# V's weights in two halves, ten tiles of V ahead of K, and the second half's Q groups earlier

## What was changed

V's weights are laid out in two halves of 256 features, so that the first two of their four transfers hold the first half. Tiles 0 to 3 are projected to the first half one after the other, and then to the second half. The second tile of x is asked for when one of the four transfers is in, the third when two are; the last two transfers of V's weights wait for the second tile of x, and K's for four to seven normalized tiles instead of one to four. Moments are taken right ahead of each tile's normalization instead of one tile ahead. K's groups come after V of tiles 9, 11 and 13. The filler of pair 0 is laid out over 14 steps with its first Q group in the first two; Q groups of the second chunk move into pairs 1 and 2, and pairs 19 and 20 have one each instead of two; the norms move from a pair's head to a few steps into it in pairs without a part of the memory term, with the PSUM bank of a group chosen to suit. The second layer norm's square root moves from pair 18 to pair 17. The diff, cut to its core:

```diff
...
-LN2_STEPS = {18: (9, 11, 13, 15), 19: (2, 8, 9, 11, 13, 15), 20: (2, 8, 9, 11, 13, 15)}
+LN2_STEPS = {18: (3, 8, 9, 11, 13), 19: (3, 8, 9, 11, 13), 20: (2, 3, 8, 9, 11, 13)}
 LN2_AT = {16 * P + k: c for c, (P, k) in enumerate((P, k) for P, ks in LN2_STEPS.items() for k in ks)}
-Q1_AT = {3: (0,), 5: (1,), 8: (2,), 11: (3,), 14: (4, 5), 15: (6,), 16: (7, 8), 17: (9, 10), 18: (11,), 19: (12, 13),
-         20: (14, 15)}
+Q1_AT = {1: (0,), 2: (1,), 3: (2,), 5: (3,), 8: (4,), 11: (5,), 14: (6, 7), 15: (8,), 16: (9, 10), 17: (11, 12),
+         18: (13,), 19: (14,), 20: (15,)}
...
-def pair_groups(P):
+def parts_of(groups):
+    return [(g, c) for g in groups for c in range(group_size(g))]
...
+def pair_parts(P):
...
-    before = Q1_AT.get(P - 1, ())
     norms = [("qn", P + 1, 0)] if 1 <= P <= 14 else [("kn", 15)] if P == 0 else []
-    norms += [("qn", j, 1) for j in before[-1:]]
+    norms += [("qn", j, 1) for j in Q1_AT.get(P - 1, ())[-1:]]
+    js = Q1_AT.get(P, ())
     if P >= F_FROM:
         f = ffn_groups(0)[at:at + 4]
-        return norms + md + f[0:1] + mf[0:2] + f[1:3] + mf[2:4] + f[3:4]
-    js = Q1_AT.get(P, ())
-    small = [("qn", js[0], 1)] if len(js) == 2 else []
-    big = [("q", P + 2, 0)] if P < 14 else []
-    if P == 0:
-        big = [("q", 1, 0)] + big
-        small = [("qn", 1, 0)]
-    big += [("q", j, 1) for j in js]
-    if len(big) == 1:
-        return norms + md + big + mf + ls
-    return norms + md + big[:1] + mf[0:2] + big[1:] + small + mf[2:4] + ls
+        groups = md + f[0:1] + mf[0:2] + f[1:3] + mf[2:4] + f[3:4]
+    elif P == 0:
+        return parts_of(norms + [("q", 1, 0), ("q", 2, 0), ("qn", 1, 0)])
+    else:
+        big = [("q", P + 2, 0)] if P < 14 else []
+        big += [("q", j, 1) for j in js]
+        small = [("qn", js[0], 1)] if len(js) == 2 else []
+        groups = md + big[:1] + mf[0:2] + ls + big[1:] + small + mf[2:4]
+    parts = parts_of(groups)
+    n = len(parts)
+    if P in MEM_AT or P in ELU_AT:
+        return parts_of(norms) + parts
+    for at, norm in reversed(list(zip((3, 7), norms))):
+        parts.insert(at * n // 16, (norm, 0))
+    return parts
...
-KN_AT = {i: (i - 6,) for i in range(6, 14)}
-KN_AT.update({14: (8, 9), 15: (10, 11)})
-SQUARE_AT = {i: (i - 6,) for i in range(6, 14)}
-SQUARE_AT.update({14: (8, 9), 15: (10, 11)})
-PRO_KN = [("kn", m) for m in range(12)]
-POST = [("k", 3, 0), ("k", 3, 1), ("k", 3, 2), ("q", 0, 0), ("kn", 12), ("kn", 13), ("k", 3, 3), ("kn", 14), ("qn", 0, 0)]
-Q_FIRST = POST[3:4]
-PAIRS = [pair_groups(P) for P in range(32)]
+KN_AT = {11: (0, 1), 12: (2, 3), 13: (4, 5), 14: (6, 7), 15: (8, 9)}
+SQUARE_AT = KN_AT
+MAX_AT = {13: (0, 1), 14: (2, 3), 15: (4, 5)}
+PRO_KN = [("kn", m) for m in range(10)]
+POST = [("kn", 10), ("kn", 11), ("k", 3, 0), ("k", 3, 1), ("k", 3, 2), ("q", 0, 0), ("kn", 12), ("kn", 13),
+        ("k", 3, 3), ("kn", 14), ("qn", 0, 0)]
+Q_FIRST = [("q", 0, 0)]
+PARTS = [pair_parts(P) for P in range(32)]
+PAIRS = [[g for g, c in p if c == group_size(g) - 1] for p in PARTS]
 FFN = [ffn_groups(0), ffn_groups(1)]
...
-def steps_of(groups):
-    parts = [(g, c) for g in groups for c in range(group_size(g))]
+def steps_of(parts):
...
-FILL = [steps_of(p) for p in PAIRS]
+FILL = [steps_of(p) for p in PARTS]
+FILL[0] = ([PARTS[0][0:8], PARTS[0][8:17]] + [PARTS[0][17 + k * 17 // 12:17 + (k + 1) * 17 // 12] for k in range(12)]
+           + [[], []])
...
+BANK = {}
+BEHIND = {}
+_last = [None, None]
+for _g, _c in (parts_of(PRO_KN + [g for g in POST if g[0] in ("kn", "qn")]) + [x for p in PARTS for x in p]
+               + parts_of(FFN_ORDER)):
+    if _c == 0:
+        _open = [b for b in range(2) if _last[b] and _last[b][1] < group_size(_last[b][0]) - 1]
+        _b = 1 - _open[0] if _open else min(range(2), key=lambda b: -1 if _last[b] is None else GI[_last[b][0]])
+        BANK[_g] = _b
+        BEHIND[_g] = _last[_b][0] if _last[_b] else None
+        _last[_b] = [_g, 0]
+    else:
+        _last[BANK[_g]][1] = _c
...
+K_AFTER = {9: 0, 11: 1, 13: 2}
 KV = []
     KV.append(("v", _i))
-    if _i % 4 == 0 and _i > 0:
-        KV += [("k", _i // 4 - 1, kc) for kc in range(4)]
+    if _i in K_AFTER:
+        KV += [("k", K_AFTER[_i], kc) for kc in range(4)]
 KV += [g for g in POST if g[0] in ("k", "q")]
...
         lnq = [lnown[:, 0:16, :], lnown[:, 16:32, :], lnoth[:, 0:16, :], lnoth[:, 16:32, :]]
-        wv = q1
+        wv = q1[:].rearrange("p a t -> p (a t)").rearrange("p (h c f) -> p h c f", h=2, f=256)
         wk = fused[:].rearrange("p a t -> p (a t)").rearrange("p (j f) -> p j f", f=2048)
...
+            def project_v_half(i, h):
+                if h == 0:
+                    t.wait_ge(S["trev"], 2 * i + 2)
+                for c in range(16):
+                    if i == 0 and c % 8 == 0:
+                        t.wait_ge(S["wv%d" % (2 * h + c // 8)], 16)
+                    ins = t.matmul(sbank[KVI["v", i]][:, 256 * h:256 * h + 256], lnq[0][:, c, i * 128:(i + 1) * 128],
+                                   wv[:, h, c, :], start=(c == 0), stop=(c == 15))
+                if h == 1:
+                    ins.then_inc(S["kv"], 1)
...
                 t.wait_ge(S["trev"], 2 * i + 2)
-                if gi >= 4:
-                    t.wait_ge(S["kvfree"], gi - 3)
+                t.wait_ge(S["kvfree"], gi - 3)
                 for c in range(16):
-                    if i == 0 and c % 4 == 0:
-                        t.wait_ge(S["wv%d" % (c // 4)], 16)
                     ins = t.matmul(sbank[gi % 4][:], lnq[i // 4][:, c, (i % 4) * 128:(i % 4 + 1) * 128],
-                                   wv[:, c, :], start=(c == 0), stop=(c == 15))
+                                   wv[:, :, c, :], start=(c == 0), stop=(c == 15))
                 ins.then_inc(S["kv"], 1)
...
             t.wait_ge(S["eye"], 16)
-            transposes(0)
-            project_v(0)
-            transposes(1)
-            for i in range(1, 16):
+            for i in range(4):
+                transposes(i)
+                project_v_half(i, 0)
+            for i in range(4):
+                project_v_half(i, 1)
+            transposes(4)
+            for i in range(4, 16):
                 if i < 15:
...
                     group(("kn", m))
-                if i % 4 == 0:
+                if i in K_AFTER:
                     for kc in range(4):
-                        project_k(i // 4 - 1, kc)
+                        project_k(K_AFTER[i], kc)
             for key in POST:
...
                             op0=ALU.mult, op1=ALU.add).then_inc(S["csu"], 1)
-            moments(1)
-            normalize(1)
-            moments(2)
-            for i in range(2, 16):
-                if i < 15:
-                    moments(i + 1)
+            for i in range(1, 16):
+                moments(i)
                 normalize(i)
-                if i >= 8:
-                    evacuate(("kn", i - 8))
+                for m in MAX_AT.get(i, ()):
+                    evacuate(("kn", m))
                 for m in SQUARE_AT.get(i, ()):
                     k_square(m)
+            evacuate(("kn", 6))
+            evacuate(("kn", 7))
+            k_square(10)
+            k_square(11)
             evacuate(("kn", 8))
...
                         elu_max(elu, k - 10)
-                    if P == LS_AT + 1 and k == 8:
+                    if P == LS_AT and k == 13:
                         ln2_scale(0)
...
         def run_act(a):
-            a.wait_ge(S["mw"], 16)
-            a.activation(wcol[:, 0:1], mw_s[:], AF.Sigmoid).then_inc(S["wcol"], 1)
...
                     a.wait_ge(S["ffree"], GI[GATES[at - 1]] + 1)
-                a.activation(th[:], fbank[GI[key] % 2][:], AF.Tanh,
+                a.activation(th[:], fbank[BANK[key]][:], AF.Tanh,
                              scale=sg_s[:, 16 * qt + it:16 * qt + it + 1]).then_inc(S["th"], 1)
...
             root(0)
+            a.wait_ge(S["mw"], 16)
+            a.activation(wcol[:, 0:1], mw_s[:], AF.Sigmoid).then_inc(S["wcol"], 1)
+            a.activation(stat[:, 1, 6:7], epsc[:], AF.Sqrt)
             for i in range(16):
-                if i < 15:
+                if i == 4:
+                    for i4 in range(4):
+                        kv_out(("v", i4))
+                if 0 < i < 15:
                     root(i + 1)
                 tile_out(i)
-                if i > 0:
+                if i == 0:
+                    root(1)
+                if i > 4:
                     kv_out(("v", i - 1))
-                    if (i - 1) % 4 == 0 and i > 1:
+                    if i - 1 in K_AFTER:
                         for kc in range(4):
-                            kv_out(("k", (i - 1) // 4 - 1, kc))
+                            kv_out(("k", K_AFTER[i - 1], kc))
             kv_out(("v", 15))
...
                             gate_tanh(key)
-                    if P == LS_AT + 1 and k == 3:
+                    if P == LS_AT and k == 11:
                         a.wait_ge(S["var2"], 1)
...
```

(33 more changed lines are left out.)

## What the kernel has to compute

```python
def layer(x):
    h = layernorm(x)
    q, k, v = h @ Wq.T, h @ Wk.T, h @ Wv.T            # 2048 -> 2048, 512, 512
    # 4 query groups x 8 heads of 64; K and V have 8 heads
    probs = softmax(q_h @ k_h.T / 8)
    a_dot = probs @ v_h
    s = elu(q)                                         # per group of 512
    a_mem = (s @ memory) / (s @ memory_norm)
    w = sigmoid(memory_weight)
    x = x + a_dot * (1 - w) + a_mem * w
    h = layernorm(x)
    gate = silu((h @ w_gate) * s_gate)                 # int8 weights, 2048 -> 8192
    return x + ((gate * ((h @ w_up) * s_up)) @ w_down) * s_down
```

## The kernel as it stood

| | before |
|---|---|
| time, median of 3 runs | 2154.11 us (2153.87 to 2157.55) |
| profiled execution, its own time | 2154.99 us |
| its span on the slowest core | 2153.2 us |
| TensorE busy | 2062.7 us (96%) |
| VectorE busy | 804.8 us (37%) |
| ScalarE busy | 786.4 us (37%) |
| GpSimd busy | 505.9 us (23%) |
| chain that ended last, by engine | PE 85%, DVE 6%, ACT 4%, issue 3%, DMA 2% |

### Its profile

One profiled execution on the slowest core, in us unless ns is written; L12 is line 12 of the kernel. 1 busy time (PEld: TensorE's weight loads), 2 busy tenths in 40 slices (PEclk: granted clock), 3 DMA queues, 4 the chain that ended last, 5 costly groups with the idle time before them and its releaser, 6 DMA issues.

```text
span 2153.2 us, 30094 instructions; the slowest of 8 cores (2138.8 to 2153.2 us)
## 1 busy us (share of the span) xinstructions
PE 2062.7 (96%) x9688; PEld 855.9 (40%) x9688; DVE 804.8 (37%) x1338; ACT 786.4 (37%) x1276; POOL 505.9 (23%) x656
## 2 busy tenths in 40 slices
PE   3898999999999999999999999999999999999999
PEld 1443222223223333334444444444444444444444
DVE  5542456576686344353352122222222222222222
ACT  2334989999887777670100100000100100000100
POOL 0000216445422534444111111111111111111111
PEclk9999999999999999999999999999999999999999
DMA  8533211122213222223444444456444444444446
GB/s 201 155 85 95 37 33 30 30 40 70 50 30 118 69 79 79 69 79 139 146 151 152 156 147 156 150 178 208 149 157 149 154 153 151 156 149 155 151 153 195
DMA packets 73555, 258.65 MB, mean 120 GB/s; under 512 B 8512, under 2 KB 8768, under 8 KB 71360
## 3 DMA queue, kind: packets, MB, share of 16 engines
q0 software_dynamic: 61344, 222.98, 34.2%
q1 hardware_dynamic: 12064, 33.76, 4.5%
HBM read 169.29 MB, written 8.39 MB: 83 GB/s over the span
## 4 chain that ended last, share of the span: by engine, by line
PE 85%; DVE 6%; ACT 4%; issue 3%; DMA 2%; DVEq 0%; ACTq 0%; POOL 0%; SPq 0%; POOLq 0%
PE pf L339 66%; PE pav L368 9%; PE ps L357 6%; ACT et L734 3%; PE ps L284 3%; PE ps L274 2%; DMA ring<-x 1%; DMA q<-wvt 1%; DVE bst L433 1%; DVE rm L503 1%; DVE qm L499 1%; DVE q L491 0%; PE pav L262 0%; DVE et L447 0%; DVE bias_s L472 0%
## 5 line engine op out<-in xcount | busy, mean ns | idle before, releaser
L339 PE MATMUL pf<-q,ring 128*128 128x512 bf16 x4096 | 897.6, 380 | 4.3 <-DVE q L595 2.6
L734 ACT ACTIVATE et<-ps,bias_s 128x512 bf16<-128x512 f32 x1024 | 621.5, 706 | 125.4 <-PE ps L359 119.6
L339 PEld LDWEIGHTS pf<-q,ring 128*128 128x128 bf16 x4096 | 399.7, 98 | 492.1 <-issue 13.5
L702 ACT ACTIVATE th<-pf,sg_s 128x512 f32<-128x512 f32 x128 | 88.1, 688 | 1038.0 <-PE pf L339 1037.9
L770 POOL DMA_DIRECT2D ring<-wf x384 | 204.6, 533 | 1072.8 <-PE pf L339 1055.1
L339 PE MATMUL pf<-fused,ring 128*128 128x512 bf16 x2048 | 447.3, 379 | 0.3 <-DVE tm L510 0.3
L339 PEld LDWEIGHTS pf<-fused,ring 128*128 128x128 bf16 x2048 | 200.0, 98 | 242.9 <-issue 2.4
L368 PE MATMUL pav<-et,v_tm 128*128 128x512 bf16 x1024 | 285.5, 381 | 4.1 <-DVE fused L550 3.3
L525 DVE SCALAR_TENSOR_TENSOR sqb<-th,pf 128x512 bf16<-128x512 f32 x128 | 88.0, 687 | 432.8 <-ACT th L702 432.6
L357 PE MATMUL ps<-q,k_fm 64*128 64x512 bf16 x512 | 185.5, 385 | 23.9 <-ACT et L734 22.9
L532 DVE SCALAR_TENSOR_TENSOR fused<-pf,su_s,sqb 128x512 bf16<-128x512 f32 x128 | 96.1, 750 | 275.0 <-PE pf L339 274.6
(11 more groups left out here) (103 smaller groups left out, 1077.0 us busy)
## 6 DMA issues: line engine op xcount, KB each, us to landing
ring<-wf POOLq DMA_DIRECT2D x384, 512.0 KB, 3.4
ring<-wqt POOLq DMA_DIRECT2D x32, 512.0 KB, 5.2
ring<-x SPq DMA_DIRECT2D x11, 1024.0 KB, 8.9
q<-x SPq DMA_DIRECT2D x5, 1024.0 KB, 6.2
x1a<-xt SPq DMA_DIRECT2D x1, 4096.0 KB, 15.9
x1b<-xt SPq DMA_DIRECT2D x2, 2048.0 KB, 9.7
yt<-x1a SPq DMA_DIRECT2D x16, 256.0 KB, 4.1
yt<-x1b SPq DMA_DIRECT2D x16, 256.0 KB, 4.0
```

The lines of the kernel that those rows point to most:

```text
L339: ins = t.matmul(bank, w, rhs, start=(c == 0), stop=(c == n - 1))
L702: a.activation(th[:], fbank[GI[key] % 2][:], AF.Tanh, scale=sg_s[:, 16 * qt + it:16 * qt + it + 1]).then_inc(S["th"], 1)
L734: a.activation(et[:, (2 * n + s) % 10, :], sbank[2 * (n % 2) + s][:], AF.Exp, bias=bias_s[:, 2 * P + s:2 * P + s + 1], scale=0.125).then_i ...
```

## On the chip

The kernel now needs 0.96% less time.

The ratio of the changed kernel to the one before is 0.9904 (95% interval 0.988 to 0.9928): 2154.43 us before (median), so about 2134 us after, 20.7 us less. The span of the profiled execution fell from 2153.2 to 2133.6 us.

The account below looks back on a forecast made before the run. The prediction took the kernel before the pairs as bound first by its loads, then by TensorE. Saving 13 us by K's end and about 5 us in the pairs gave 2136 us, range 2127 to 2147.

Parts of the forecast that it names:

- 13 from the prologue: Prologue, up to K's end: K ends near 171 us instead of 184, 13 us saved.
- 5 from the pairs: Pairs: the second pair's bias wait gone and norms moved off pair heads, together about 5 us.
- the order of the moments: Prologue, VectorE: moments no longer run one tile ahead of the normalization; no size of its own given.
- half of V's weights being enough to begin: Prologue, start of V: work can begin with half of V's weights; no size of its own given.
- K's place: Prologue: K's weights after four tiles, ten V tiles before K, which begins at about 81 us; no separate size.
- 4.0 us a MB: Prologue loads: 15 MB fetched by 59.7 us gives this rate, so 19 MB are in at about 76 us.
- 4.9 us more: Prologue: time from a tile's landing to its transposes, as for the seventh tile; puts K's beginning at 81 us.
- the mis-sized sum of 90 us: Prologue after 81 us: rest of V (7 x 3.45), K (4 x 13.81), transposes, Q and K's norms, about 90 us.
- the wait of the second pair's exponentials for their bias: Start of the pairs: the second pair's 2.8 us wait for its bias should go.
- The moved Q groups: Pairs 1 and 2, with both engines full, lose what pairs 19 and 20 give back: nothing net.
- The norms a few steps into a pair: Perhaps ten pairs: norms a few steps in rather than at the head take some tenths of a us off each.
- The risk that was named: Split V loses its lead to colliding transfers, moved groups cost 3.5 us each: about 2160 us; chance of slower 0.05.

## Looking back

### Why the total was right and its parts were not

The kernel became 20.7 us faster (ratio 0.9904, 0.988 to 0.9928). The prediction said 2136 us, 18 us of gain: 13 from the prologue and 5 from the pairs. Measured up to the end of pair 21, on the slowest core of each kernel, it was 7.7 from the prologue and 12.0 from the pairs; in the median of the eight cores, about 5 and 12.7. Two errors cancelled: that the total came out was luck.

The causes, each by taking one part of the change back: in the prologue above all VectorE's order of work (K ended 9.0 us later without it); in the pairs the layout of pair 0's filler (4.4 us) and the earlier second layer norm (3.7 us).

**The main cause in the prologue is VectorE's order, not the place of K.** The prediction named the order of the moments among four things, beside half of V's weights being enough to begin, K's weights coming late and ten V tiles ahead of K; it worked out the gain from the transfers alone, with K beginning when 19 MB are in. With K's groups and weights put back to their former places, K ended at 176.60 us against 176.17 and the time was the same (ratio 0.9906 against 0.9904): K's place, which the prediction counted on, gave nothing. With the moments put back one tile ahead of the normalization, K ended at 185.18 us and the kernel took 2144.4 to 2144.5 us: 9.0 us, more than the whole gain of the prologue. With V's weights whole, K ended at 179.76 us and the kernel took 2137 to 2139 us: the halves are worth 3.6 us. The two don't add up to 7.7 us; each was measured with all the rest in place. What the order would give to the kernel before by itself was not run, nor was the new order of x's and V's transfers taken back by itself: its share stays open.

VectorE's timeline before shows the mechanism (start, length, line; in brackets the idle time before and its releaser; L433 are a tile's moments, L447 its normalization):

```profile
49.22 2.47 DVE L433 BATCH_NORM_STATS2 bst<-q 128x6 f32<-128x512 f32 x4
52.45 1.34 DVE L447 TENSOR_SCALAR et<-ring,stat 128x2048 bf16<-128x2048 f32 x1
59.81 2.47 DVE L433 BATCH_NORM_STATS2 bst<-ring 128x6 f32<-128x512 f32 x4 [6.01 <-DMA ring<-x]
63.05 1.34 DVE L447 TENSOR_SCALAR et<-q,stat 128x2048 bf16<-128x2048 f32 x1
```

Tile 5, counted from 0, had its moments at 49.22 us and was normalized at 63.05, because the moments of tile 6 stood between and tile 6 landed at 59.7. So work one tile ahead made a tile wait for the transfer behind its own; and since a staging buffer is refilled only after its normalization, the wait held back the next transfer too (tile 5's normalization ended at 64.40 us, and the transfer of tile 8 into its buffer was asked for at 64.46). In the changed kernel (L480 and L494) the two follow each other:

```profile
26.21 2.46 DVE L480 BATCH_NORM_STATS2 bst<-q 128x6 f32<-128x512 f32 x4
30.07 1.35 DVE L494 TENSOR_SCALAR et<-q,stat 128x2048 bf16<-128x2048 f32 x1
31.33 2.46 DVE L480 BATCH_NORM_STATS2 bst<-ring 128x6 f32<-128x512 f32 x4
35.60 1.35 DVE L494 TENSOR_SCALAR et<-ring,stat 128x2048 bf16<-128x2048 f32 x1
```

**Why the prologue gave 5 us less than predicted.** The prediction took 4.0 us a MB, from 15 MB by 59.7 us (the fourth MB of K's weights in fact landed at 62.5 us), so 19 MB at 76 us; with 4.9 us more the eleventh tile of x was to be in TensorE at 81 us, and the work left after it to take 90 us. On the slowest core the 19 MB were in at 74.2 us, but the tile came into TensorE at 83.44 us, 9 us after its landing; on the eight cores it came at 77.1 to 83.5 us. From there to the end of K it took 92.7 us (176.17 - 83.44), and within 0.1 us the same on every core. One cause of the lateness is a wait that the change itself brought: the square root of tile 5's variance, which its normalization needs, stands on ScalarE behind the copies of four V tiles, which wait for the second half of their features. VectorE sat idle for it (its timeline):

```profile
42.21 2.47 DVE L480 BATCH_NORM_STATS2 bst<-q 128x6 f32<-128x512 f32 x4
...
52.50 0.16 DVE L487 RECIPROCAL stat<-stat 128x1 f32<-128x1 f32 x1 [7.45 <-ACT stat L714]
53.03 1.35 DVE L494 TENSOR_SCALAR et<-q,stat 128x2048 bf16<-128x2048 f32 x1
```

With that root ahead of the copies, the first K group started 4.4 us earlier, K ended at 171.78 us (2.7 us earlier in the median of eight cores) and the kernel took 2130.0 to 2132.4 us. The other 2.7 us are the mis-sized sum of 90 us: its own terms add up to about 91 at the lengths in this trace, and two waits of TensorE for K's norms add 1.1.

**Pair 0: right in kind, too small in size.** The prediction expected 2.8 us from the wait of the second pair's exponentials for their bias. From the last copy of K to the end of pair 0 the changed kernel took 28.01 us against 32.41, 4.4 less. With pair 0's filler laid out evenly again, pairs 0 and 1 took 4.4 us more, the wait of 2.8 us was back, and the kernel took 2137.6 to 2141.8 us, once 2159.6. What makes up the 1.6 us beyond the wait was not isolated.

**The moved Q groups: right.** The prediction gave nothing net to moving two of TensorE's groups from pairs 19 and 20 into pairs 1 and 2. With them put back, pairs 1 and 2 were 3.9 us shorter, pairs 16 to 21 5.4 longer, and the ratio was 0.9916 against 0.9904, with intervals that overlap.

**The norms a few steps into a pair: no gain seen.** Some tenths in each of ten pairs were expected; pairs 3 to 15 took 284.56 us against 284.12. Single pairs moved (pair 3 by -2.5 us, pairs 7, 10 and 13 by +1.2 to +1.5), the sum did not. No run took the norms back by themselves.

**The second layer norm: missing from the sum.** Its square root moved from pair 18 to pair 17, with its sums and chunks earlier. With this alone taken back, pairs 16 to 21 took 144.63 us against 140.90, and the kernel 2138.6 to 2141.7 us: 3.7 us that the prediction did not count. ScalarE loads a table for the root and another for the exponentials behind it (chain of waits of the kernel before, pair 18):

```profile
588.98 1.28 ACT L744
...
590.92 1.28 ACT L734
```

Each load takes 1.28 us. The Trainium skill, ScalarE: Activation LUTs, section What ACT_TABLE_LOAD costs, gives about 1283 ns for such a load; the trace agrees. The section adds a drain of about 1380 ns to each switch; here none shows, the root starts at 590.27 us, as its load ends. In the changed kernel the switch is still there, in pair 17, which got 2.4 us longer on the slowest core (1.1 in the median) while pair 18 got 4.3 shorter. Why pair 17 bears it better was not isolated. Of the 11.3 us in pairs 16 to 21, the Q groups are 5.4 (paid for in pairs 1 and 2) and the layer norm 3.7; some 2 us, less than the 3.2 us by which like kernels differ there, stay open.

**The risk that was named did not come.** The prediction saw a slower kernel, about 2160 us, if pairs 19 and 20 gave nothing back and the split V lost its lead. Pair 19 went from 23.73 to 19.07 us, and pairs 1 and 2 grew by 3.2 us, not by 3.5 each.

### What to carry to other kernels

Work on the next tile ahead of the end of this one looks like good pipelining. Here, on an engine that takes its work in the order of the program and with the transfers as the limit, it made a tile wait for the next tile's transfer, and the buffer that the tile held delayed the transfer after; K ended 9.0 us later with that order. So read, for each tile, the time from its landing to its release, and not only who is busy. When work is deferred (here the second half of V), look at what stands behind it in the queue of the engine that drains it. And check a predicted total by its stretches: here 13 + 5 was predicted and 7.7 + 12.0 measured, and the total alone would have hidden that K's new place was worth nothing. Where the cores differ as much as here, look at all of them and not only at the slowest.

### What was not expected of the hardware

The first transposes waited until 14.2 us for a 32 KB transfer, the identity matrix, asked for at 1.95 us; tile 0 had been normalized 1.8 us earlier (12.46 us). The transfer took 12.0 us to land. Beside it ran 1 MB of x from SyncE's queue, its own, and 2 MB, as read, of V's weights from GpSimd's (TensorE's waits of the changed kernel):

```profile
PE pav L298 <- DMA eyeb_s<-eyeb: 14.2, 1, 14.2
```

The Trainium skill, DMA: Bandwidth & Descriptors, section Issuing engines are not separate DMA queues, says that transfers started by different engines run on the same 16 DMA engines and interleave. The 12.0 us of this small one fit that, but no run shows how long it takes without the others.
